# A float32 self-attention's products on TensorE in four column groups of 32 instead of two of 64

**Profiler page.** How to read it: one execution, slowest core, us unless ns; L and a number is a source line. 1 busy time by engine, 2 the same in 40 slices (tenths; PEclk the granted TensorE clock), 3 DMA queues, 4 the chain that set the end, 5 groups by cost and what they waited for, 6 DMA issues and landing times.

```text
span 955.0 us, 17221 instructions
## 1 busy us (share of the span) xinstructions
PE 937.8 (98%) x6370; PEld 598.0 (63%) x6370; DVE 597.6 (63%) x1715; ACT 532.0 (56%) x1337; POOL 213.2 (22%) x376
## 2 busy tenths in 40 slices
PE   8999999999999999999999999999999899999996
PEld 4544455545444444565777778777776576878885
DVE  2556555576555555555448888888887534567776
ACT  3555665665566556654546666766665432345552
POOL 0030000000000000020224343343432211146665
PEclk9999999999999999999999999999999999999999
DMA  9310101001013100002401102111001321011100
GB/s 314 153 40 23 39 24 33 14 23 40 23 40 89 40 23 23 24 12 68 136 1 56 56 1 78 56 43 36 1 22 45 96 75 44 29 39 34 45 23 34
DMA packets 25896, 47.66 MB, mean 50 GB/s; under 512 B 2366, under 2 KB 16725, under 8 KB 24917
## 3 DMA queue, kind: packets, MB, share of 16 engines
q1 hardware_dynamic: 25812, 46.56, 14.7%
HBM read 31.87 MB, written 14.68 MB: 49 GB/s over the span
## 4 chain that ended last, share of the span: by engine, by line
PE 92%; DVE 4%; ACT 1%; POOL 1%; issue 1%; POOLq 0%; DVEq 0%
PE a_ps_s L660 17%; PE a_ps_o L729 13%; PE a_ps_s L710 13%; PE t_ps_c L1450 7%; PE t_ps_w L1430 6%; PE t_ps_a L246 5%; PE t_ps_s L2042 4%; PE t_ps_o L2061 3%; PE a_ps_o L1018 3%; PE a_ps_s L996 3%; PE t_ps_w L1438 2%; PE t_ps_f L2080 1%; PE t_ps_x L1509 1%; PE t_ps_c L1491 1%; PE t_ps_h L1473 1%; PE t_ps_s L2050 1%
## 5 line engine op out<-in xcount | busy, mean ns | idle before, releaser
L801 ACT ACTIVATE a_probs<-a_probs,a_negmax 128x1024 f32<-128x1024 f32 (+7 forms) x256 | 195.0, 763 | 126.3 <-DVE a_negmax L854 126.3
L854 DVE CUSTOM_DVE_ANT_0 a_probs<-a_ps_s,a_hide 128x1024 f32<-128x1024 f32 (+4 forms) x160 | 126.5, 821 | 93.0 <-PE a_ps_s L710 93.0
L729 PE MATMUL a_ps_o<-a_probs,a_v_s 128*64 128x512 f32 (+3 forms) x768 | 134.4, 492 | 0.0
L710 PE MATMUL a_ps_s<-a_q_t,a_k_t 64*64 64x512 f32 (+7 forms) x1536 | 128.1, 471 | 0.0
L660 PE MATMUL a_ps_s<-a_xt,a_w 128*64 128x512 f32 (+1 forms) x520 | 115.6, 586 | 1.5 <-DVE a_negmax L854 1.5
L710 PEld LDWEIGHTS a_ps_s<-a_q_t,a_k_t 64*64 64x64 f32 x1536 | 65.2, 133 | 60.9 <-issue 54.2
L729 PEld LDWEIGHTS a_ps_o<-a_probs,a_v_s 128*64 128x64 f32 x768 | 49.8, 136 | 78.0 <-issue 71.4
L660 PEld LDWEIGHTS a_ps_s<-a_xt,a_w 128*64 128x64 f32 x520 | 36.7, 137 | 65.4 <-issue 60.5
L1430 PE MATMUL t_ps_w<-k_wk,t_nt 128*128 128x390 f32 (+1 forms) x192 | 70.5, 517 | 0.1
L1597 ACT ACTIVATE t_pr<-t_ps_w,t_mx 128x78 f32<-128x78 f32 x256 | 60.1, 335 | 15.5 <-DVE t_mx L1714 15.2
L1450 PE MATMUL t_ps_c<-k_vw,t_pt 128*128 128x256 f32 x300 | 67.3, 379 | 0.0
(11 more groups left out here) (223 smaller groups left out, 1567.9 us busy)
## 6 DMA issues: line engine op xcount, KB each, us to landing
d_heads<-a_out SPq DMA_DIRECT2D x16, 512.0 KB, 2.8
t_heads<-d_heads SPq DMA_DIRECT2D x8, 1024.0 KB, 5.4
a_w<-in_a_w SPq DMA_DIRECT2D x8, 384.0 KB, 4.0
x_wkv<-in_w_t SPq DMA_DIRECT2D x2, 1024.0 KB, 11.7
t_xb<-in_x SPq DMA_DIRECT2D x8, 256.0 KB, 5.7
d_x<-t_x SPq DMA_DIRECT2D x4, 512.0 KB, 6.5
a_xb<-d_x SPq DMA_DIRECT2D x2, 1024.0 KB, 8.5
d_x<-a_x SPq DMA_DIRECT2D x16, 128.0 KB, 1.7
```

The source lines that it names most:

```text
L710: mm = pe.matmul(ps_s[c * DH:(c + 1) * DH, h, at:at + hi - lo], k_t[rows, m % 2, keys:keys + DH], q_t[rows, m % 2, lo:hi], start=True, sto ...
L729: mm = pe.matmul(ps_o[rows, lo:hi], v_s[:, i % 2, k, rows], probs[:, i % 2, h, at:at + hi - lo], start=j == 0, stop=last)
L801: nc.scalar.activation(probs[:, i % 2, h, lo:lo + n], probs[:, i % 2, h, lo:lo + n], ACT.Exp, bias=negmax[:, m % 2, j, h:h + 1], scale=-1. ...
L854: nc.vector.tensor_tensor_reduce(to, held, hidden, -1.0, 3.4e38, ALU.add, ALU.min, negmax[:, m % 2, j, h:h + 1]).then_inc(maxed, 1)
```

**Timings so far.**

- median of 3 runs: 957.55 us (956.83 to 957.56)
- the profiled execution's own time: 956.78 us
- its span in the trace: 955.0 us
- TensorE matmul (PE) busy: 937.8 us, 98%
- TensorE weight load (PEld) busy: 598.0 us, 63%
- VectorE (DVE) busy: 597.6 us, 63%
- ScalarE (ACT) busy: 532.0 us, 56%
- mean granted TensorE clock: 0.998
- share of PE in the chain that ended last: 92%

**Reference program.**

```python
q = jnp.einsum('bld,hdk->bhlk', source, Wq) + bq[None, :, None, :]
k = jnp.einsum('bld,hdk->bhlk', source, Wk) + bk[None, :, None, :]
v = jnp.einsum('bld,hdk->bhlk', source, Wv) + bv[None, :, None, :]
scores = jnp.einsum('bhqd,bhkd->bhqk', q, k) / math.sqrt(dk)
mask = jnp.triu(jnp.full((Ln, Ln), -jnp.inf, dtype=scores.dtype), k=1)
attn = jax.nn.softmax(scores + mask, axis=2)      # over the queries of a key
out = jnp.einsum('bhqk,bhkd->bhqd', attn, v)
heads = out.transpose(0, 2, 1, 3).reshape(out.shape[0], Ln, -1)
return heads @ Wc + bc
```

**Patch.** All products of the first self-attention are written to four groups of 32 partitions instead of two of 64. The scores of a tile of 128 keys are computed in four groups of 32 keys, with 0, 32, 64 or 96 first queries left out (96, 64, 32 or 0 in the tiles of `EXCHANGED`, where the four groups of keys stand in the opposite order). The projections and the product of probabilities and values compute what they did before, with four matmuls on 32 held columns in place of two on 64. The mask in exchanged order is loaded in four pieces of 32 partitions instead of two of 64.

```diff
--- before.py
+++ after.py
@@ -53,15 +53,15 @@
 def score_pieces(tiles, places, exchanged):
 
     pieces = []
-    for c in range(2):
+    for c in range(4):
         begun = 0
         for k, (kt, place) in enumerate(zip(tiles, places)):
-            upper = c != (kt in exchanged)
-            lo, q0 = kt * P + upper * DH, kt * P
+            group = 3 - c if kt in exchanged else c
+            lo, q0 = kt * P + group * 32, kt * P
             while lo < S:
                 at = place + lo - q0
                 hi = min(S, lo + 512 - at % 512)
-                pieces.append((begun, c, k, lo, hi, at, kt * P + upper * DH))
+                pieces.append((begun, c, k, lo, hi, at, kt * P + group * 32))
                 begun, lo = begun + hi - lo, hi
     pieces.sort()
     ends = {at >= S: n for n, (_, _, _, _, _, at, _) in enumerate(pieces)}
@@ -527,10 +527,10 @@
         self.loads = [self.pair_load(0)] + x_parts + [(self.bqk[:], src["a0_bqk"], self.bqk_in)]
         self.loads += [(self.bv[:], src["a0_bv"].broadcast_to([P, NP0, P]), self.bias_in),
                        (self.hide[:, 0:P], src["tri"][:, 0, :], self.bias_in),
-                       (self.hides[0:DH, 0:P], src["tri"][DH:P, 0, :], self.bias_in),
-                       (self.hides[DH:P, 0:P], src["tri"][0:DH, 0, :], self.bias_in)]
+                       *((self.hides[g * 32:(g + 1) * 32, 0:P], src["tri"][P - (g + 1) * 32:P - g * 32, 0, :], self.bias_in)
+                         for g in range(4))]
         self.late = [(self.xt[:, :, S:], src["xt"][:, :, S:], self.x_in[3]), self.pair_load(1)]
-        self.n_bias = 4 * 16
+        self.n_bias = 6 * 16
 
     def pair_load(self, hp):
         return (self.w[:, hp % 2], self.src["a0_w"][hp], self.w_in[hp % 2])
@@ -654,10 +654,10 @@
                         x_of = xt[:, e, b * S + tok:b * S + (tok + P if which == V else hi)]
                         w_of = w[:, hp % 2, which, e, :]
                         held, moving = (x_of, w_of) if which == V else (w_of, x_of)
-                        for c in range(2):
-                            cols = slice(c * DH, (c + 1) * DH)
-                            of = (1 - c) if which == V and tok // P in EXCHANGED else c
-                            mm = pe.matmul(bank[cols, at:at + (P if which == V else hi - lo)], held[:, of * DH:(of + 1) * DH], moving,
+                        for c in range(4):
+                            cols = slice(c * 32, (c + 1) * 32)
+                            of = (3 - c) if which == V and tok // P in EXCHANGED else c
+                            mm = pe.matmul(bank[cols, at:at + (P if which == V else hi - lo)], held[:, of * 32:(of + 1) * 32], moving,
                                            start=e == 0, stop=e == DC - 1)
                 return mm
 
@@ -707,7 +707,7 @@
                         tail = True
                     for h in range(2):
                         rows = slice(h * DH, (h + 1) * DH)
-                        mm = pe.matmul(ps_s[c * DH:(c + 1) * DH, h, at:at + hi - lo], k_t[rows, m % 2, keys:keys + DH],
+                        mm = pe.matmul(ps_s[c * 32:(c + 1) * 32, h, at:at + hi - lo], k_t[rows, m % 2, keys:keys + 32],
                                        q_t[rows, m % 2, lo:hi], start=True, stop=True)
                         if last:
                             mm.then_inc(scores, 1)
@@ -724,9 +724,9 @@
                     for lo, hi in pieces(kt * P):
                         last = all(ORDER[n] * P >= hi for n in range(j + 1, KT))
                         at = place + lo - kt * P
-                        for h in range(2):
-                            rows = slice(h * DH, (h + 1) * DH)
-                            mm = pe.matmul(ps_o[rows, lo:hi], v_s[:, i % 2, k, rows], probs[:, i % 2, h, at:at + hi - lo],
+                        for c in range(4):
+                            rows = slice(c * 32, (c + 1) * 32)
+                            mm = pe.matmul(ps_o[rows, lo:hi], v_s[:, i % 2, k, rows], probs[:, i % 2, c // 2, at:at + hi - lo],
                                            start=j == 0, stop=last)
                     mm.then_inc(pv, 1)
 
```

**Estimate beforehand.** TensorE was taken to bound the changed stage, its chain of waits being only matmuls. 957.55 - 3.4 (columns) + 0.4 (issue and starts) = 954.55 us; predicted 954.5 us, 8 times in 10 between 953.2 and 975.

**After the run.** New time over old: 0.9979, so close to no change.

| | before | after |
|---|---|---|
| median of 9 runs | 956.95 us (956.50 to 957.56) | 954.82 us (954.13 to 955.59) |
| ratio | | 0.9979, 95% interval 0.9970 to 0.9987 |
| span in the trace | 955.0 us | 953.0 us |
| TensorE records of matmul / weight load | 6370 / 6370 | 10203 / 10218 |

What follows compares the result with a forecast made beforehand.

Steps and rivals of the forecast that it cites:

- That four groups run side by side as two do: Score matmuls on TensorE: assumed that four column groups run concurrently like two, so 2,048 columns at 1.67 ns save 3.4 us.
- That a load of 32 columns takes its path half as long as one of 64: Weight loads, tightest in the values' projection (busy 57.1 of 58.8 us): assumed half the time each, at twice the count.
- The strongest case for slower, about 1,010 us: Values' projection: loads or issues cost per instruction, adding 57.1 us less 1.7 us of room; slower by over 0.2%: 0.33.
- The columns' term, 3.4 us: Scores: 2,048 fewer columns at 1.67 ns each take away 3.4 us, from 7.8 to about 7.6 us a block.
- The allowance of 0.4 us for quarters: All products changed: twice as many matmuls and weight loads were to add 0.4 us in all, for issue and starts.
- doubled instructions: Every product changed: matmuls and weight loads twice as many, counted as added work within 0.4 us in all.

**Why the prediction was right, and where its terms were off.**

The prediction said 954.5 us and the kernel took 954.82, 2.1 us less than before. The main cause is the one forecast: 2,048 fewer score columns on a TensorE that nothing keeps waiting. With all products in quarters (four groups of 32 columns of the array, where halves are two groups of 64) and the score columns left in, the kernel took 957.68 us; leaving them out as changed gives 954.82, 2.9 us less.

That the time was met to 0.3 us is partly luck. The forecast was a fall of 3.0 us (3.4 for the columns less 0.4 for the quarters), and it was 2.1. Both terms were off to the same side, by 0.5 and 0.4 us, and the kernel before, taken as 957.55 us, had a median of 956.95 over nine runs, which hid 0.6 us of that.

**That four groups run side by side as two do: right.** The prediction took this from the halves. The projections, whose columns did not change, took 3.43 us for 2,048 columns before and after, with 16 and with 32 matmul records. (The prediction calls that stretch half of a projection; its records are those of both halves, and the 2,048 columns and 1.67 ns stand.) A score unit of few, long pieces went from 2.62 to 2.54 us. The Trainium skill's page "TensorE: Matmul & The Clock Gate", Part 3, tells of matmuls in different column groups that run concurrently; the trace agrees, with 3.43 us either way.

**That a load of 32 columns takes its path half as long as one of 64: right.** The values' projection was the place to see it, with the load path busy for 57.1 of 58.8 us. Afterwards it was 57.0 of 59.2 us for twice as many loads, 28 ns each for 56, and a stretch of it took 3.49 us as before. The strongest case for slower, about 1,010 us, hung on a load that costs the same at any width, and did not come.

**The columns' term, 3.4 us: right in the scores, a little large in the sum.** At equal products and widths, leaving the columns out shortened the scores by 0.22 us a block (7.84 to 7.62), 3.5 us in all. The stretches behind them, products of probabilities and values, grew by 0.04 us a block (8.20 to 8.24), 0.6 us. They grew only behind the two score units that now end on pieces of four different widths, by 0.01 and 0.03 us; behind the second unit, which ends on four pieces of 512 columns, the product kept its 2.71 us. That the different widths are the reason, or that the border between two stretches is drawn by modelled ends, is only argued.

**The allowance of 0.4 us for quarters: too small.** With the columns left in, quarters cost 0.05 us a block, 0.8 us in all. It does not lie in issue and starts, where the prediction put it, but in one score unit. The first and third score unit and the products of probabilities and values gain 0.01 to 0.03 us a stretch or stay; a first load of 110 ns in place of 137 would account for that. The second score unit alone costs 0.10 us more, 1.6 us in all. There a tile at column 896 is cut at the PSUM bank at 1024, which leaves pieces of 64 and 128 columns, and in the change of 32, 64, 96 and 128. With the unit's two tiles in the other order, so that no piece is under 128 columns, its scores fell from 2.69 to 2.58 us and the kernel to 953.4 us; in halves the same swap left the unit at 2.63 us and the kernel at 956.6 us, against 957.3 without it and within the noise. Short pieces do not cost this everywhere. The third score unit of the changed kernel ends on pieces of 128, 96, 64 and 32 columns and still went from 2.52 to 2.39 us, more than the 0.11 us that its 64 fewer columns are worth, with 0.03 us more in the product behind it. The price was seen only where the short pieces stand in front of four pieces of 512 columns. Nor is a full load path enough for it: the weight loads were busy for 0.23 of 0.23 us where the short pieces run, but for 0.63 us on end in the faster unit with the swapped tiles. Why the short pieces cost what they do stays open.

**What the prediction did not see: why the other products had to be in quarters too.** It counted their doubled instructions as a cost. With the scores in quarters and the query and key projections and the product of probabilities and values in halves, the kernel took 957.91 us, and the whole gain was lost. The values' projection has to be in quarters for the order of its keys, and behind a product in halves it took 3.63 us instead of 3.49. Two of the three products of probabilities and values took 0.02 us more each. Putting only that projection into quarters in the kernel before gave 959.5 us, slower by 2.4 us, with the same 3.63. With only the query and key projections back in halves it was those that grew, from 3.43 to 3.58 us, at two places a block, and the kernel took 960.6 us. So a change of the form in which the array is split costs 0.14 to 0.15 us where the form did not change before. Where the split of the rows changes anyway, as from a projection (128 rows) to the scores (64 rows), changing the columns in the same step added nothing: the second and third score unit took 2.69 and 2.39 us behind projections in halves and in quarters alike, and the first unit, in halves, 2.62 us behind a values' projection in either.

The weight loads show where that time goes. Where the form stays, the first load of the values' projection starts before the last matmul of the product in front of it does (280.28 and 280.31 us in the changed kernel), and the projection's first matmul starts 0.40 us behind that last one. With halves in front of it, the first load waits until 282.70 us, 0.52 us after the last matmul has started, and the first matmul starts with it. So the next product's weights are not loaded under the running matmuls when the form changes; the same 0.52 us stand at the other changes of form behind a matmul of 512 columns, in the kernel before too. The Trainium skill's "TensorEngine Tiling (Array Packing)", Tiling Modes, Key Properties, says that changing the mode, and not just the tile, drains TensorE; the trace agrees, with this late first load and 0.14 to 0.15 us for one change.

The trace before could have told of that price. A projection, which keeps the form of the product in front of it, takes 3.43 us / 2,048 = 1.67 ns a column. The first score unit, with 1,472 columns, takes 2.62 us, which is 0.16 more than that rate gives, and the product of probabilities and values, 1,536 columns, takes 2.73 us, 0.16 more. Both change the form on entering.

**What to carry to other kernels.**

Splitting the array finer pays about the columns that it lets you leave out (here 2.9 of 3.4 us, before the price of the split), as long as matmuls and loads scale with the width; check it at the product whose load path is already full. Keep all products that stand next to each other in one form, and change rows and columns of it in one step, since each further change cost here about as much as 85 float32 columns (0.14 us / 1.67 ns). Try the order of tiles in which a bank boundary leaves no short pieces of all groups in front of long ones: here pieces of 32 to 128 columns in front of pieces of 512 gave back 0.11 us a block, 1.4 us in the medians, of what the columns brought, while the same lengths at the end of a unit cost at most 0.03 us a block.

**What the runs showed of the hardware.**

A short float32 matmul did not hit a floor at 32 columns. These are groups of the changed kernel, all score matmuls by their form; columns as in the page:

```profile
L710 PE MATMUL a_ps_s<-a_q_t,a_k_t 64*32 64x128 f32 x128 | 12.3, 269 | 0.0
...
L710 PE MATMUL a_ps_s<-a_q_t,a_k_t 64*32 64x96 f32 x128 | 10.6, 243 | 0.0
...
L710 PE MATMUL a_ps_s<-a_q_t,a_k_t 64*32 64x64 f32 x128 | 8.9, 216 | 0.0
...
L710 PE MATMUL a_ps_s<-a_q_t,a_k_t 64*32 64x32 f32 x128 | 7.3, 191 | 0.0
```

Each step of 32 columns takes 25 to 27 ns off the record, down to the shortest. The ends of matmuls are modelled, but their starts say the same: the second record of such a matmul starts 28, 56, 83 and 109 ns after the first, for 32, 64, 96 and 128 columns. The Trainium skill's "TensorEngine Tiling (Array Packing)", Instruction Overhead, says that a matmul of one column has the latency of one of 60, for an overhead of some 60 cycles. In columns the trace does not bear that out, 28 ns for 32 against 56 for 64. Counted in cycles it cannot test it: 28 ns at the granted clock (1.00 in these stretches, 2.4 GHz) are 67 cycles. The load of a narrower weight is shorter too, 110 ns for 32 columns and 137 for 64.
